# One expert kernel: batch 6's rows for expert 0 placed by one-hot products, a group of value products moved behind the last scores, the last scaling split between two engines

## The chip, the core and the metric

The kernel runs on one core of a Trainium2 chip. The metric is device time in microseconds (us) of one execution; the median of the runs is compared. The engines are TensorE (PE in the profile; its weight loads are PEld), VectorE (DVE), ScalarE (ACT), GpSimd (POOL) and SyncE (SP, which here only issues DMAs).

## What is computed

A transformer layer on 8 batches of 256 tokens of width 128: attention of 16 heads of width 8 behind a layer norm, then, behind another layer norm, a mixture of 8 experts (two per token, at most 384 tokens each). The reference, cut to what matters:

```python
x = x + attention(layernorm(x))           # rotary embedding, 16 heads, softmax
xf = layernorm(x).reshape(2048, 128)
probs = softmax(xf @ w_router)            # 8 experts
gate, eidx = top_k(probs, 2)
gate = gate / sum(gate)
oh = one_hot(eidx, 8).reshape(2048 * 2, 8)
pos = cumsum(oh, axis=0) - 1              # a token's slot within its expert
posk = sum(pos * oh, axis=-1)
keep = posk < 384                         # capacity
expert_in[e, slot] += xf * keep           # 8 x 384 rows
h = relu(expert_in @ w1 + b1)
y = (h @ w2 + b2)[eidx, slot]
x = x + sum(y * gate)
```

## The kernel before, in words

**Stages.** Attention goes batch by batch. Step s (from -1 on) computes scores and softmax of batch s, head by head (h = 0 to 15), while the maxima for the next batch, the output projection and second layer norm of batch s - 1, and the routing of batch s - 2 are laid between the heads. Each engine runs its instructions in the order in which they are written, and waits at semaphores; nothing is reordered. So a waiting instruction holds all that stands behind it on its engine.

**One head** on PE is `attend(s, h)`: the score products (L420; in steps before the last also products for the next batch's maxima, L425). ACT takes the exponential into one of eight buffers P (L706, `probs`). `values(b, n)` (L457) multiplies four heads' probabilities by the values, for n = 0 to 3. `spin` (L376) is a product of zeros whose result nobody reads; it keeps PE busy.

**Behind attention** a batch b goes through `o_transpose` (PE, L471), `normalise` (DVE, L934, L936), `on_transpose` (L478), `copy_on` (ACT, L759), `project_out` (L493, L496), `norm2_stats` (DVE, L947, L950), `deviation2` (POOL, L1155, L1156, L1176, L1177), `shift_norm2` (DVE, L927), `norm2` (ACT, L740: two tiles of 128 tokens, written into the rows `pay`), `xn2_transpose` (L503), `copy_xn2`, `router` (L509), `choose` (DVE, L956 to L962: the two experts), `positions` (PE, L517 to L521: running counts), and `place` (DVE, L973 to L989), whose last instruction, L989, says that a batch's destination slots are ready (`slot_ok`).

**Dispatch.** `dispatch(b)` on POOL (L1191) then scatters the batch's rows to the array `rows` in device memory, ordered by expert, by four indirect DMAs: two for the first choice (c = 0, tiles 0 and 1), two for the second (c = 1). For batch 6 two of them stand ahead of batch 7's `deviation2` and two behind it. SP loads an expert's 384 rows back with `load_expert(e, done)` (L346).

**Expert 0 is an exception.** Its rows are loaded early (semaphore `first_in`), as soon as batches 0 to 6 are in `rows`, and batch 7's rows are added without going through memory: DVE's `first_places` (L1050 to L1061) compares each token's slot in expert 0 with the numbers 1 to 384, which gives a 128 x 384 matrix of zeros and ones per tile, and PE multiplies the rows by it (L643) into the PSUM bank in which the loaded rows are transposed by the identity (L647). So `dispatch(7)` must not write expert 0's rows before that early load has read them, and waits for `first_in`:

```python
                if b == BATCHES - 1:
                    pool.wait_ge(first_in, 16)
```

and the load waits for both parities' counts of dispatched batches, batch 6's among them:

```python
            sp.wait_ge(sent[0], 16 + 16 * TILES * TOPK * BATCHES // 2)
            sp.wait_ge(sent[1], 16 + 16 * TILES * TOPK * (BATCHES // 2 - 1))
            load_expert(0, first_in)
```

Expert 1 has no such path: its rows are loaded when all of batch 7 is dispatched, and `gather(1)` (PE, L636) waits for them. The experts then follow each other on PE: L656, L657, L660 for the first layer, L674 for the second. Results are scattered (POOL, L1280), read back and merged.

## Time and profile before

| what | us |
|---|---|
| median of 3 runs (range) | 241.12 (240.76 to 241.6) |
| the profiled execution | 241.6 |
| its span, first to last instruction | 239.8 |
| PE busy | 215.4 (90%) |
| DVE busy | 173.9 (73%) |
| ACT busy | 127.6 (53%) |
| POOL busy | 122.5 (51%) |

The profile shows one execution, the slowest of the three; 1.8 us of its time lie outside the span. All starts below are microseconds from the span's start. Attention with its routing fills the span up to about 178 us, the experts follow to about 222 us, and the merge ends it. Fp32 products stand in the trace as two passes, so that one product of the code is "x2" there; transposes are one pass.

### The profile page before, as it was taken

The page shows a single profiled execution, that of the slowest core. Times are in us where ns is not written, and L with a number is a line of the kernel's source. Part 1 is how long each engine was busy: PE and PEld are TensorE (multiplying, and loading weights), DVE is VectorE, ACT ScalarE, POOL GpSimd, SP SyncE. Part 2 cuts the span into 40 slices and gives each one's busy share as a digit, 9 for nine tenths or more (in the row PEclk, how much of TensorE's full clock was granted, in tenths as well). Part 3 has the DMA queues.
Part 4 walks back from the last instruction along what each step waited for, and adds up shares of the span by engine and source line. Part 5 has one row for each costly group of instructions (what it writes and reads, how often), then busy time and mean ns, then how long its engine had stood idle before and what let it go on. Part 6 is the DMA issues. An engine that isn't in the chain of part 4 may idle for free.

```text
span 239.8 us, 5260 instructions
## 1 busy us (share of the span) xinstructions
PE 215.4 (90%) x1817; PEld 147.0 (61%) x1817; DVE 173.9 (73%) x500; ACT 127.6 (53%) x272; POOL 122.5 (51%) x200
## 2 busy tenths in 40 slices
PE   7899988999999999999998999989978999999134
PEld 2455664566656757656665666654447899999122
DVE  4888897788899899898997992454334677787134
ACT  7242877576677766866867777662302333331001
POOL 6767773061627727628547073543542477557400
PEclk9999999999999999999999999999999999999957
DMA  7434182517227237049153041200013611101196
GB/s 221 100 93 141 35 298 84 149 28 213 74 85 198 81 116 218 29 127 283 42 161 106 5 129 31 88 22 5 4 34 96 175 44 47 44 37 53 47 322 203
DMA packets 28603, 25.58 MB, mean 107 GB/s; under 512 B 3443, under 2 KB 23945, under 8 KB 28576
## 3 DMA queue, kind: packets, MB, share of 16 engines
q1 hardware_dynamic: 24384, 18.27, 26.2%
q0 software_dynamic: 2240, 4.97, 5.9%
q10 hardware_dynamic: 1952, 1.99, 2.6%
q8 instruction: 15, 0.25, 0.5%
q14 instruction: 12, 0.10, 0.1%
HBM read 10.56 MB, written 8.64 MB: 80 GB/s over the span
## 4 chain that ended last, share of the span: by engine, by line
PE 64%; DVE 10%; ACT 8%; DMA 8%; issue 5%; POOL 3%; SPq 1%; ACTq 0%; POOLq 0%; DVEq 0%
PE bank L420 15%; PE bank L457 10%; PE bank L674 8%; PE bank L388 7%; DVE negmax L920 4%; PE bank L376 4%; DMA P<-pairs 3%; ACT P L706 3%; PE bank L425 2%; PE bank L656 2%; PE bank L660 2%; DMA QK<-rows 2%; PE bank L657 2%; PE bank L487 2%; PE bank L414 2%
## 5 line engine op out<-in xcount | busy, mean ns | idle before, releaser
L920 DVE TENSOR_REDUCE negmax<-bank 128x2 f32<-128x512 f32 x128 | 82.7, 695 | 6.9 <-PE bank L425 6.4
L706 ACT ACTIVATE P<-bank 128x512 f32<-128x512 f32 x128 | 71.9, 592 | 29.2 <-PE bank L420 28.0
L420 PE MATMUL bank<-QK 64*128 64x256 f32 x256 | 53.1, 314 | 1.7 <-ACT P L706 1.3
L425 PE MATMUL bank<-QK 62*128 62x256 f32 x256 | 52.9, 314 | 0.0
L420 PEld LDWEIGHTS bank<-QK 64*128 64x128 f32 x256 | 35.5, 185 | 22.7 <-issue 11.9
L1191 POOL DMA_INDIRECT rows<-pay,dest x32 | 32.0, 1000 | 25.3 <-DVE pay L989 10.5
L425 PEld LDWEIGHTS bank<-QK 62*128 62x128 f32 x256 | 35.3, 185 | 3.5 <-DVE negmax L920 1.5
L457 PE MATMUL bank<-P,VA 128*32 128x256 f32 x512 | 34.3, 385 | 1.5 <-ACT P L706 1.5
L1280 POOL DMA_INDIRECT pairs<-P,token x24 | 23.5, 981 | 10.5 <-issue 6.2
L376 PE MATMUL bank<-idle 128*128 128x512 bf16 x93 | 27.1, 404 | 1.2 <-DVE one L992 1.2
L674 PE MATMUL bank<-w2s,P 128*128 128x128 f32 x192 | 23.3, 276 | 0.1
L674 PEld LDWEIGHTS bank<-w2s,P 128*128 128x128 f32 x192 | 22.3, 192 | 0.5 <-DVE P L1103 0.5
L856 ACT ACTIVATE P<-bank,b1s 128x384 f32<-128x384 f32 x16 | 9.3, 582 | 22.3 <-PE bank L660 22.3
L1200 POOL TENSOR_SCALAR mparts<-negmax 128x16 fp32r<-128x16 f32 x16 | 3.3, 204 | 34.6 <-DVE negmax L920 34.6
L457 PEld LDWEIGHTS bank<-P,VA 128*32 128x32 f32 x512 | 13.4, 109 | 11.8 <-ACT P L706 3.1
L388 PE MATMUL bank<-xT,W 128*128 128x256 f32 x64 | 17.6, 402 | 0.3 <-ACT xT L716 0.3
L903 DVE SCALAR_TENSOR_TENSOR rot<-bank,W,C 128x256 f32<-128x256 f32 x32 | 13.9, 478 | 4.5 <-PE bank L388 4.3
L376 PEld LDWEIGHTS bank<-idle 128*128 128x128 bf16 x93 | 9.3, 103 | 11.8 <-issue 3.9
L257 POOL TENSOR_TENSOR rope<-rot 128x512 f32<-128x512 f32 x7 | 8.9, 1275 | 9.1 <-DVE rot L903 9.1
L1103 DVE TENSOR_SCALAR P<-bank,b1s 128x384 f32<-128x384 f32 x16 | 9.9, 616 | 5.1 <-PE bank L660 5.0
L388 PEld LDWEIGHTS bank<-xT,W 128*128 128x128 f32 x64 | 11.0, 189 | 3.7 <-ACT xT L716 1.2
L731 ACT ACTIVATE P<-xin,shift,rstd 128x128 f32<-128x128 f32 x16 | 6.7, 482 | 10.4 <-DVE shift L895 10.4
(142 smaller groups left out, 344.1 us busy)
## 6 DMA issues: line engine op xcount, KB each, us to landing
QK<-parts SPq DMA_DIRECT2D x48, 128.0 KB
w1s<-w SPq DMA_DIRECT2D x8, 256.0 KB, 4.5
w2s<-w SPq DMA_DIRECT2D x8, 256.0 KB, 5.1
pairs<-blank SPq DMA_DIRECT2D x4, 512.0 KB
QK<-rows SPq DMA_DIRECT2D x9, 195.0 KB, 3.8
rows<-blank POOLq DMA_DIRECT2D x2, 780.0 KB, 5.2
xin<-x SPq DMA_DIRECT2D x8, 128.0 KB, 3.6
P<-pairs SPq DMA_DIRECT2D x4, 256.0 KB, 5.4
```

The source lines that it names most:

```text
L376: mm(ps[:, 0:cols], idle[:, 0:128], idle[:, 0:cols], start=True, stop=True)
L388: i = mm(ps[:, T * n:T * n + T], W[:, c:c + 128], xT[:, b], start=True, stop=True)
L420: return mm(score_ps[h % 2][:, T * t:T * t + T], q[head_rows(b), h, 1, 128 * t:128 * t + 128], q[head_rows(b), h, 0, :], start=True, stop= ...
L425: return mm(max_bank(b * HEADS + h)[:, T * t:T * t + T], q[used, h, 0, 128 * t:128 * t + 128], q[used, h, 1, :], start=True, stop=True)
L457: i = mm(pv_ps[32 * j:32 * j + 32, T * grp:T * grp + T], VA[:, b % 2, c + 32 * j:c + 32 * j + 32], P[:, (4 * n + j) % 8, T * t:T * t + T], ...
L674: last = mm(ye[:, 128 * t:128 * t + 128], hT[:, c, 128 * t:128 * t + 128], w2s[:, e, c], start=(c == 0), stop=(c == CHUNKS - 1))
L706: fn(P[:, h % 8], score_ps[h % 2][:], ACT.Exp, scale=float(HD) ** -0.5).then_inc(prob_ok, 1)
L903: i = V.scalar_tensor_tensor(out=into[:, n], in0=ps[:, T * n:T * n + T], scalar=W[:, W_BIAS + first + n:W_BIAS + first + n + 1], in1=C[:, ...
L920: V.tensor_reduce(negmax[:, h // HALF, :, h % HALF], max_bank(g)[:].rearrange("p (t k) -> p t k", t=TILES), axis=AX.X, op=ALU.max, negate= ...
L1103: V.tensor_scalar(hT[:, c], bank[c][:, 0:CAPACITY], b1s[:, e, c:c + 1], 0.0, ALU.add, ALU.max).then_inc(hV_ok, 1)
L1191: G.indirect_dma_start(out=rows, out_offset=bass.IndirectOffsetOnAxis(ap=dest[:, p, t, c:c + 1], axis=0), in_=pay[:, p, c, t], in_offset=N ...
L1280: G.indirect_dma_start(out=pairs, out_offset=bass.IndirectOffsetOnAxis(ap=token[:, e, t:t + 1], axis=0), in_=yg[:, e % 2, t], in_offset=No ...
```

## The change

Three edits. First, batch 6's rows for expert 0 are placed by one-hot products too: the early load now takes batches 0 to 5 alone, so that `dispatch(6)` is what waits for `first_in`, and `dispatch(7)` no longer does. `first_places` is split into `first_slots(b)` and `first_places(b)`, run for both batches, and PE's `place_first(6)` with the identity products of the loaded rows stands where twelve spins stood. Second, in the last attention step `values(7, 2)`, the values of heads 8 to 11, moves from behind head 13 to behind head 15, `positions(6)` and `exp_gap(6)` move behind all heads, the spins of heads 2 and 14 go, and the copy of half of O moves from head 14 to head 12. Third, tile 1 of batch 7's last scaling is done by DVE, tile 0 by ACT as before.

```diff
-        place_of = [old_p[:, c:c + CAPACITY] for c in (1536, 3456)]
+        place_of = [[old_p[:, c:c + CAPACITY] for c in columns] for columns in ((0, CAPACITY), (1536, 3456))]
...
@@ SP @@
-            sp.wait_ge(sent[0], 16 + 16 * TILES * TOPK * BATCHES // 2)
-            sp.wait_ge(sent[1], 16 + 16 * TILES * TOPK * (BATCHES // 2 - 1))
+            for p in range(2):
+                sp.wait_ge(sent[p], 16 + 16 * TILES * TOPK * (BATCHES // 2 - 1))
             load_expert(0, first_in)
-            sp.wait_ge(sent[1], 16 + 16 * TILES * TOPK * BATCHES // 2)
+            for p in range(2):
+                sp.wait_ge(sent[p], 16 + 16 * TILES * TOPK * BATCHES // 2)
             load_expert(1, xe_in[1])
@@ PE @@
-                    if s == BATCHES - 1 and h in (1, 2, 3, 9, 11, 12, 13, 14):
+                    if s == BATCHES - 1 and h in (1, 3, 9, 11, 12, 13):
                         spin(bank[5], 1)
...
-                    if s == BATCHES - 1 and h == 15:
-                        positions(s - 1)
...
-                    if h == at(s, 15, 13) and live(s):
+                    if h == 15 and live(s):
                         values(s, 2)
+            def place_first(b, first, final):
+                for t in range(TILES):
+                    pe.wait_ge(place_of_ok, TILES * (b - (BATCHES - 2)) + t + 1)
+                    i = mm(psB[:, 0:CAPACITY], pay[:, b % 2, 0, t, 0:D], place_of[b % 2][t],
+                           start=(first and t == 0), stop=(final and t == TILES - 1))
+                return i
             last = BATCHES - 1
+            positions(last - 1)
             values(last, 3)
...
             project_out(last)
-            spin(bank[0], 12)
+            pe.wait_ge(mT_ok, 2 * BATCHES)
+            pe.wait_ge(v_ok, BATCHES)
+            place_first(last - 1, True, False)
+            pe.wait_ge(first_in, 16)
+            for n in range(SLOT_TILES):
+                mm(psB[:, 128 * n:128 * n + 128], xe[:, 0, n, 0:D], ident, start=False, stop=False)
+            spin(bank[0], 2)
             xn2_transpose(last)
...
             positions(last)
-            spin(bank[0], 9)
+            spin(bank[0], 8)
...
-            pe.wait_ge(first_in, 16)
-            for t in range(TILES):
-                pe.wait_ge(place_of_ok, t + 1)
-                i = mm(bank[4][:, 0:CAPACITY], pay[:, last % 2, 0, t, 0:D], place_of[t], start=(t == 0),
-                       stop=(t == TILES - 1))
-                if t == 0:
-                    for n in range(SLOT_TILES):
-                        mm(bank[4][:, 128 * n:128 * n + 128], xe[:, 0, n, 0:D], ident, start=False, stop=False)
-            i.then_inc(xeT_ps, 1)
+            place_first(last, False, True).then_inc(xeT_ps, 1)
@@ ACT @@
-                for t in range(TILES):
+                for t in range(TILES if b < BATCHES - 1 else 1):
                     i = fn(pay[:, b % 2, 0, t, 0:D], xin[:, b, t], ACT.Identity, bias=shift2[:, t:t + 1],
...
-                    if s == BATCHES - 1 and h == 15:
-                        exp_gap(s - 1)
...
-                    if s == BATCHES - 1 and h == 14:
+                    if s == BATCHES - 1 and h == 12:
                         copy_o_last(0)
             last = BATCHES - 1
+            exp_gap(last - 1)
             second_rows(last - 1)
@@ DVE @@
             place(last - 1)
+            first_slots(last - 1)
             normalise(last)
+            first_places(last - 1)
             norm2_stats(last)
             shift_norm2(last)
+            dve.wait_ge(shift2_ok, BATCHES)
+            dve.wait_ge(x1_ok, BATCHES)
+            V.tensor_scalar(pay[:, last % 2, 0, 1, 0:D], xin[:, last, 1], rstd2[:, 1:2], shift2[:, 1:2],
+                            ALU.mult, ALU.add).then_inc(xn2_half, 1)
             choose(last)
             place(last)
-            for t in range(TILES):
-                first_places(t)
+            first_slots(last)
+            first_places(last)
@@ POOL @@
-                if b == BATCHES - 1:
+                if b == BATCHES - 2:
                     pool.wait_ge(first_in, 16)
```

How the instructions then stand. On PE, from head 13's scores of the last step on, before (L420 scores, L509 the router's products, L457 values, L376 a spin, L517 to L521 `positions(6)`):

```order
L420 MATMUL bank<-QK 128x256 [waits prob_ok]
L420 MATMUL bank<-QK 128x256
L509 MATMUL bank<-W,xn2T 128x8 [waits xn2T_ok]
L509 MATMUL bank<-W,xn2T 128x8
L457 MATMUL bank<-P,VA 32x256 [waits prob_ok]
L457 MATMUL bank<-P,VA 32x256 x7
L376 MATMUL bank<-idle 128x512
L420 MATMUL bank<-QK 128x256 [waits prob_ok]
L420 MATMUL bank<-QK 128x256
L420 MATMUL bank<-QK 128x256 [waits prob_ok]
L420 MATMUL bank<-QK 128x256
L517 MATMUL bank<-seen,every 128x8 [waits chosen_ok]
```

and in the change, from the same place (each line number is larger by 1 to 5):

```order
L421 MATMUL bank<-QK 128x256 [waits prob_ok]
L421 MATMUL bank<-QK 128x256
L512 MATMUL bank<-W,xn2T 128x8 [waits xn2T_ok]
L512 MATMUL bank<-W,xn2T 128x8
L421 MATMUL bank<-QK 128x256 [waits prob_ok]
L421 MATMUL bank<-QK 128x256
L421 MATMUL bank<-QK 128x256 [waits prob_ok]
L421 MATMUL bank<-QK 128x256
L458 MATMUL bank<-P,VA 32x256 [waits prob_ok]
L458 MATMUL bank<-P,VA 32x256 x7
L522 MATMUL bank<-seen,every 128x8 [waits chosen_ok]
```

The group L457 (now L458) and a spin went from between head 13 and head 14 to behind head 15, without the spin, and `positions(6)` follows it. Further on PE, behind the output projection of batch 7, before (L503 transposes the scaled rows):

```order
L496 MATMUL bank<-W,OT 128x128 [waits OT_ok]
L496 MATMUL bank<-W,OT 128x128
L376 MATMUL bank<-idle 128x512 x12
L503 MATMUL bank<-C,pay 128x128 [waits hit_ok,xn2_ok]
L503 MATMUL bank<-C,pay 128x128
```

and in the change (L618 is `place_first(6)`, L636 the identity products):

```order
L497 MATMUL bank<-W,OT 128x128 [waits OT_ok]
L497 MATMUL bank<-W,OT 128x128
L618 MATMUL bank<-P,pay 128x384 [waits place_of_ok,v_ok,mT_ok]
L618 MATMUL bank<-P,pay 128x384 [waits place_of_ok]
L636 MATMUL bank<-C,QK 128x128 [waits first_in]
L636 MATMUL bank<-C,QK 128x128 x2
L377 MATMUL bank<-idle 128x512 x2
L506 MATMUL bank<-C,pay 128x128 [waits xn2_half,hit_ok,xn2_ok]
L506 MATMUL bank<-C,pay 128x128
```

The twelve spins became two one-hot products, three identity products and two spins, with waits for `place_of_ok` and `first_in` ahead of the transposes. On POOL the last dispatches, of batch 6 (L1191, two of its four), batch 7's `deviation2`, batch 6's other two, and batch 7, before:

```order
L1191 DMA rows<-pay,dest 3072x130 [waits slot_ok]
L1191 DMA rows<-pay,dest 3072x130
L1155 TENSOR_SCALAR rstd<-mv 128x2 [waits sent1,stats2_ok]
L1156 TENSOR_TENSOR rstd<-rstd,minus_half 128x2 [waits pool_chain]
L1176 CAST pay<-tok 128x4
L1177 TENSOR_SCALAR tok<-tok 128x4 [waits pool_chain]
L1191 DMA rows<-pay,dest 3072x130 [waits rows2_ok,slot_ok]
L1191 DMA rows<-pay,dest 3072x130
L1191 DMA rows<-pay,dest 3072x130 [waits first_in,slot_ok]
L1191 DMA rows<-pay,dest 3072x130
L1191 DMA rows<-pay,dest 3072x130 [waits rows2_ok]
```

and in the change, the same stretch:

```order
L1211 DMA rows<-pay,dest 3072x130 [waits first_in,slot_ok]
L1211 DMA rows<-pay,dest 3072x130
L1175 TENSOR_SCALAR rstd<-mv 128x2 [waits sent1,stats2_ok]
L1176 TENSOR_TENSOR rstd<-rstd,minus_half 128x2 [waits pool_chain]
L1196 CAST pay<-tok 128x4
L1197 TENSOR_SCALAR tok<-tok 128x4 [waits pool_chain]
L1211 DMA rows<-pay,dest 3072x130 [waits rows2_ok,first_in,slot_ok]
L1211 DMA rows<-pay,dest 3072x130
L1211 DMA rows<-pay,dest 3072x130 [waits slot_ok]
L1211 DMA rows<-pay,dest 3072x130
L1211 DMA rows<-pay,dest 3072x130 [waits rows2_ok]
```

The order is the same; the wait for `first_in` moved from the first dispatch of batch 7 to that of batch 6, ahead of `deviation2` (the name also stands at batch 6's second pair).

## Rows read from the trace of the kernel before

**Rows 1.** The chain that ended last, 134 to 151: start, duration, what.

```profile
146.29 0.21 PE bank L376
...
149.84 0.01 PE bank L517
...
150.02 0.98 PE bank L457 x13
```

**Rows 2.** The same chain, 156 to 186.

```profile
158.28 0.54 PE bank L509 x4
158.82 1.00 PE bank L457 x16
...
160.14 0.44 PE bank L420 x2
...
162.11 1.07 PE bank L457 x16
...
169.79 1.07 POOL rows L1191
...
173.32 2.38 DMA QK<-rows
...
176.52 0.34 POOL rows L1191
...
180.35 2.10 DMA rows<-pay,dest
...
182.47 2.55 DMA QK<-rows
```

**Rows 3.** Timeline of DVE, 160 to 176; in brackets idle before and its releaser.

```profile
163.17 0.16 DVE L989 TENSOR_TENSOR pay<-pay,e 128x2 f32<-128x2 f32 x1
164.38 0.36 DVE L934 RECIPROCAL rsum<-bank 128x32 f32<-128x32 f32 x1 [1.05 <-PE bank L471]
...
166.91 0.50 DVE L947 BATCH_NORM_STATS2 stats<-bank 128x6 f32<-128x128 f32 x2 [1.72 <-PE bank L496]
...
174.16 0.15 DVE L989 TENSOR_TENSOR pay<-pay,e 128x2 f32<-128x2 f32 x1
...
174.61 0.75 DVE L1061 TENSOR_SCALAR P<-number,first_slot 128x384 f32<-128x384 f32 x2
```

**Rows 4.** Timeline of POOL, 155 to 180.

```profile
158.03 0.98 POOL L1191 DMA_INDIRECT rows<-pay,dest  x1 [0.30 <-issue]
...
164.10 0.99 POOL L1191 DMA_INDIRECT rows<-pay,dest  x1 [4.34 <-DVE pay L989]
...
167.78 0.19 POOL L1155 TENSOR_SCALAR rstd<-mv 128x2 f32<-128x2 f32 x1 [1.41 <-DVE mv L950]
```

**Rows 5.** Timeline of ACT, 160 to 176.

```profile
161.46 0.60 ACT L706 ACTIVATE P<-bank 128x512 f32<-128x512 f32 x1
...
169.07 0.88 ACT L740 ACTIVATE pay<-xin,shift,rstd 128x128 f32<-128x128 f32 x2 [0.96 <-DVE shift L927]
```

**Rows 6.** Timeline of PE, 164 to 186.

```profile
166.71 2.75 PE L376 MATMUL bank<-idle 128*128 128x512 bf16 x12
...
175.93 0.88 PE L643 MATMUL bank<-P,pay 128*128 128x384 f32 x2 [1.05 <-DMA QK<-rows]
...
177.97 0.59 PE L376 MATMUL bank<-idle 128*128 128x512 bf16 x2
...
185.06 0.55 PE L636 MATMUL bank<-C,QK 128*128 128x128 f32 x3 [0.76 <-DMA QK<-rows]
```

**Rows 7.** Busy time by stretch: PE, PEld, DVE, ACT, POOL, granted clock, DMA share, GB/s.

```profile
170.00:176.00 6.00, 4.91 (x31) 2.31 (x31) 3.11 (x23) 0.90 (x3) 1.84 (x2) 1.00 0.15 37
```

**Rows 8.** One line of SP, the loads of expert rows (L346).

```profile
DMA to landing us min/median/max: 2.4/3.8/5.2
```

**Rows 9.** Timeline of all engines, 194 to 196.

```profile
194.48 0.42 DVE L1068 CAST QK<-w1s 128x512 fp32r<-128x512 f32 x1
194.66 1.08 POOL L1280 DMA_INDIRECT pairs<-P,token  x1 [0.30 <-issue]
```

More of the change, by code:

```diff
@@ L210, in build @@
         out_sent = sem("out_sent")
-        number_ps, number_ok, first_in, first_slot_ok, place_of_ok = (
-            sem(n) for n in ("number_ps", "number_ok", "first_in", "first_slot_ok", "place_of_ok"))
+        number_ps, number_ok, first_in, first_slot_ok, place_of_ok, xn2_half = (
+            sem(n) for n in ("number_ps", "number_ok", "first_in", "first_slot_ok", "place_of_ok", "xn2_half"))
         dve_chain, pool_chain = sem("dve_chain"), sem("pool_chain")
@@ L849, in _ @@
                 act.wait_ge(xeT_ps, e + 1)
-                fn(xeT[:, j, 0], bank[4][:, 0:CAPACITY], ACT.Copy).then_inc(xeT_ok, 1)
+                fn(xeT[:, j, 0], (bank[4] if e else psB)[:, 0:CAPACITY], ACT.Copy).then_inc(xeT_ok, 1)
                 if e == 0:
@@ L1046, in _, with first_slots, first_places @@
                         shift_norm2(s - 1)
[L1048 to L1062 removed]
+            def first_slots(b):
+                p, turn = b % 2, 2 * (b - (BATCHES - 2))
+                V.tensor_tensor(in_first[:, p], onehot[:, :, 0, 0], onehot[:, :, 1, 0], ALU.add
+                                ).then_inc(first_slot_ok, 1)
+                dve.wait_ge(first_slot_ok, turn + 1)
+                V.scalar_tensor_tensor(
+                    out=first_slot[:, p].unsqueeze(2),
+                    in0=psC[:, POS:POS + EXPERTS * TILES].rearrange("p (t e) -> p t e", e=EXPERTS)[:, :, 0:1],
+                    scalar=1.0, in1=in_first[:, p].unsqueeze(2), op0=ALU.add, op1=ALU.mult
+                ).then_inc(first_slot_ok, 1)
+            def first_places(b):
+                p, turn = b % 2, 2 * (b - (BATCHES - 2))
+                dve.wait_ge(first_slot_ok, turn + 2)
+                dve.wait_ge(pv_ok, 4 * BATCHES)
+                dve.wait_ge(number_ok, SLOT_TILES)
+                for t in range(TILES):
+                    V.tensor_scalar(place_of[p][t], number[:], first_slot[:, p, t:t + 1], 1.0, ALU.is_equal, ALU.mult
+                                    ).then_inc(place_of_ok, 1)
             def split_w1(e):
@@ L1074, in split_x @@
                 dve.wait_ge(xeT_ok, e + 1)
-                V.tensor_tensor(xeT[:, j, 1], bank[4][:, 0:CAPACITY], xeT[:, j, 0].bitcast(fp32), ALU.subtract
+                V.tensor_tensor(xeT[:, j, 1], (bank[4] if e else psB)[:, 0:CAPACITY], xeT[:, j, 0].bitcast(fp32), ALU.subtract
                                 ).then_inc(xelo_ok, 1)
```

25 lines of the change are left out of this document (8 added, 17 removed).

## Prediction

> **What bounds the kernel now.** I read the chain that ended last first, over the stretch that the change touches [rows 1, 2]. Up to 160.6 us it is PE nearly without a break: head after head of scores, the values in between. Then it leaves PE. The last values (`values(7, 3)`) start at 162.11 [rows 2], although PE, with two heads of 0.44 from 160.14 on and `positions(6)`'s 0.18 behind them [rows 2, 1], had been free since 161.2: they wait for the last exponential, which ACT began only at 161.46 [rows 5]. From there the chain runs through batch 7's normalisation and `deviation2` (POOL, 167.78 [rows 4]), and then it follows batch 6, not batch 7: POOL issues batch 6's second choices from 169.79 on, their last row lands just ahead of 173.32, SP loads expert 0's rows in 2.38 us, and only at 176.52 does POOL issue batch 7's first dispatch. The four issues end in a last one at 180.35 which needs 2.10 us to land, the load of expert 1 takes 2.55 us [rows 2], and `gather(1)` starts on PE at 185.06 after PE stood idle for 0.76 us [rows 6]. From there to the end the experts follow each other on PE, and nothing that they wait for comes at a fixed time: whatever moves 185.06 moves the end by as much.
>
> The DVE rows show what that costs. Batch 7's slots are ready at 174.16 + 0.15 = 174.31 [rows 3]. What POOL needs from such an event to its first dispatch is in the same trace for batch 6: ready at 163.17 + 0.16 = 163.33 [rows 3], dispatch at 164.10 with no other wait [rows 4], so 0.77 us. Batch 7 could start at 175.08; it starts at 176.52.
>
> **Part 1: `dispatch(7)` no longer waits for `first_in`.** It becomes bound by its own slots: 176.52 - 175.08 = 1.44 us gained. The wait goes to `dispatch(6)`, so what is late next must be looked at. The early load now needs batches 0 to 5: batch 5's last issue stands at 158.03 [rows 4] and lands 2.10 later by [rows 2], at 160.13, about when the last scores are done. With the load's 2.38 to 2.55 us [rows 2] `first_in` comes at 162.6. Batch 6's slots came at 163.33 and come about 1 us earlier in part 2, so both reach POOL at about the same time, and batch 6's first two issues run from about 163.3 to 165.8 (two times 0.98 plus a gap of 0.30 [rows 4]). Behind them in POOL's queue stands `deviation2(7)`, which started at 167.78 and comes 1.4 to 1.5 us earlier: 166.3. Half a microsecond of slack; the wait costs nothing while that cover lasts, and beyond it one for one.
>
> The added work. DVE: `first_slots(6)` (two instructions; 174.61 - 174.31 = 0.30 us for both by [rows 3]) goes into the 1.05 us that DVE idles before the reciprocal, and `first_places(6)` (0.75 us) into the 1.72 us before the statistics [rows 3]. In both gaps the idle time is left over, since what DVE waits for there comes from PE and shifts with everything else; without the cover they would cost 0.30 and 0.75. PE: two one-hot products and three identity products take 177.97 - 175.93 = 2.04 us [rows 6] where they stand now; moved and with two spins of about 0.23 (2.75 / 12 [rows 6]) they fill 2.5 us. They replace twelve spins of 2.75 us, behind which PE still idled until the scaled rows came. So nothing is added. Without the spins' cover it would be 2.0 us. Behind the slots of batch 7 only batch 7's own products are left for PE. Expert 0 gets ready as early as before against its slots or a little earlier, but `gather(1)` waits for expert 1's rows in any case, 0.76 us [rows 6], and that wait stays as long as the dispatch sets the end.
>
> **Part 2: the last attention step.** From the router's products (158.28) to `values(7, 3)` (162.11) PE takes 3.83 us [rows 2]. In the new order stand there: the router 0.54, the scores of heads 14 and 15, 0.44 each, `values(7, 2)` 1.00 [rows 2], and `positions(6)` 150.02 - 149.84 = 0.18 [rows 1]. Sum 2.60. Is the last exponential done by then? Head 15's scores end 1.4 us behind the start of the router, at 159.7, and the exponentials of heads 14 and 15 take 0.60 each [rows 5], one behind the other from 159.3: the last is done at 160.5, and the values start at 160.9. PE sets it. Gain 3.83 - 2.60 = 1.23 us. From both sides: at least 0.9, if ACT is 0.3 late after the copy that now stands behind head 12; at most 1.5, if PE overlaps the small products.
>
> The spin of head 2 stands in the unbroken PE stretch, 0.21 us [rows 1]; I take the 0.21, with nothing as the other end (if ACT or DVE sets one of the later heads). Head 14's spin is inside the 3.83 already.
>
> **Part 3: the scaling split.** ACT took 0.88 us for two tiles of batch 7 [rows 5], 0.44 each; since two that follow each other may overlap a little, I count 0.40 as saved. DVE has nothing else to do there, and 128 x 128 elements cannot take it longer than the 0.42 us that it has for 128 x 512 [rows 9]. So the gain lies between nothing (DVE's own wait for the shift before it is long) and 0.44. It acts on batch 7's slots, since transposes, router, choice and positions follow from it in a row.
>
> **Sum.** 1.44 + 1.23 + 0.21 + 0.40 = 3.28 us on the time of `gather(1)`. The profiled execution took 241.6, which gives 238.3. It is 0.48 above the median of the runs, so for the median 241.12 - 3.28 = 237.8.
>
> **A row and a rule on DVE and POOL.** In the new order `first_places(7)` runs on DVE from 0.30 to 1.05 us behind the slots [rows 3], and batch 7's first dispatch starts 0.77 behind them, so they overlap; before, POOL was waiting then. The nearest row has a DVE copy from 194.48 to 194.90 across the start of an indirect DMA at 194.66, which took 1.08 instead of 0.98 us [rows 9, 4]: 0.1 us. I take nothing to 0.1. The Trainium skill (SBUF — State Buffer, § Who interferes with whom) says that a copy or `tensor_scalar` of VectorE in a two-port mode locks GpSimd out of its SBUF ports for its whole length, so that it cannot write descriptors. By that rule POOL would go on only at 1.05 instead of 0.77: 0.3 us, and the sum would be 3.0 and the median 238.1. The row bears out a third of it.
>
> **Rivals.**
> 1. *The front part does not move.* ACT or `first_in` holds the last values or the last statistics where they are, and only parts 1 and 3 count: 1.44 + 0.40 = 1.84, time 239.3. For it: ACT's queue got a copy in head 12, and the gap before it is short. Against it: ACT idles for most of the last heads, and in the present trace `values(7, 3)` waits for an exponential that was itself waiting for scores behind other PE work. Chance 12%.
> 2. *DVE holds POOL until `first_places(7)` ends.* The first dispatch of batch 7 then goes on 1.05 us behind the slots instead of 0.77 [rows 3], 0.3 us less gain, 238.1. Its page is the one named above. The row of 0.1 us speaks for a part of it, and none shows the whole; it lies inside the first case's range and has 10% of the first case's 78.
> 3. *Slower: the early load comes late and holds POOL's queue.* The longest of the nine loads took 5.2 us instead of 2.4 [rows 8]. Issued at 160.1 such a load lands at 165.3, the first two dispatches of batch 6 end at 168.4, and `deviation2(7)` is 2.1 us late: gain 1.2, time 239.9. For a time above the present one the load would need more than 2.4 + 0.5 + 3.3 = 6.2 us. Against it: the 5.2 belongs to a train of nine loads, this one is alone. Chance of any loss from it 5%, of more than the gain 2%.
> 4. *Slower: PE's clock drops.* Twelve spins and three more go. Over 170 to 176 us PE was busy for 4.91 of 6.00 us, with a gap of 1.05, and the granted clock was 1.00, that is 2.4 GHz [rows 6, 7]; the new stretches have shorter gaps than that. If it fell to 1.2 GHz, each microsecond of back-to-back products would cost one more; from 3.3 us on it decides. 3%.
> 5. *The change does nothing* (the end is set elsewhere): only if the 0.76 us wait before `gather(1)` were no wait for the dispatch; the chain says that it is. 2%.
>
> **How the numbers follow.** The forecast together with rival 2 has 78% and its own range of 237.1 (the upper bounds 1.44 + 1.5 + 0.21 + 0.44 make 3.6, and 0.4 is for the scatter of the runs) to 238.6; rival 1 reaches to 239.3, 3 to 239.9. The range 237.0 to 239.4 leaves out most of rivals 3, 4 and 5. A measurement of this kernel cannot tell less than 0.3%, 0.7 us, from no change. Faster by more: 78 + 12 + 3 from rival 3 = 93%. Within it: 3%. Slower: 4%.
>
> **What would show it.** Right, if the changed profile has the last values 1.2 to 1.5 us earlier, at about 160.7; the first dispatch of batch 6 near 163.3 and released by the early load or the slots; `deviation2(7)` without POOL busy up to its start; one scaling on ACT and one on DVE side by side; batch 7's first dispatch 0.8 us behind L999 (the former L989) and not behind a load; `gather(1)` at about 181.8, still after an idle moment that ends with a DMA. Wrong, if POOL runs dispatches without a gap from 163 into `deviation2`, if the first dispatch of batch 7 takes over 1.1 us or starts later than 0.8 behind the slots, if PE's wait before `gather(1)` is gone (then PE sets the end), or if the granted clock is below 1.00 between 163 and 185 us.

## The result and the profile after

The changed kernel took 239.18 us (median of 4 runs, 238.41 to 240.48) against 241.19 us for the kernel before (4 runs): ratio 0.9897, 95% interval 0.9857 to 0.9938. Repeated later with 12 runs beside 17 of before, it was 239.76 against 242.02, ratio 0.9898 (0.9872 to 0.9924). (One run each of the changed kernel and of the first experiment was slow and is left out of medians and ratios.) So it is faster by 1.0%: 2.5 us by the ratios, 2.0 and 2.3 by the medians. The first median lies inside the forecast range of 237.0 to 239.4, near its upper end, and every one of these gains is short of the forecast of 3.3.

The profiled execution took 240.48 us with a span of 238.7, 1.1 less than before. Its rows that answer to [rows 2 to 6] follow. PE from the last scores to the counts of batch 7 (start, duration, engine, line, operation; in brackets the idle time before and what ended it):

```profile
157.81 0.61 PE L512 MATMUL bank<-W,xn2T 128*128 128x8 f32 x4
...
160.31 1.07 PE L458 MATMUL bank<-P,VA 128*32 128x256 f32 x16
...
168.93 0.44 PE L506 MATMUL bank<-C,pay 128*128 128x128 f32 x2 [1.47 <-ACT pay L749]
...
170.41 2.29 PE L377 MATMUL bank<-idle 128*128 128x512 bf16 x5
172.50 0.21 PE L522 MATMUL bank<-seen,every 128*128 128x8 bf16 x1
```

The last values start at 160.31 instead of 162.11 [rows 2], and no bracket stands there: PE no longer waits for an exponential. From the router's products (L512) to them are 2.50 us. But the transposes of batch 7's scaled rows (L506) wait 1.47 us, and the five spins behind the router take 2.29 us where the spins have about 0.23 each in [rows 6].

POOL over the dispatches:

```profile
164.76 0.99 POOL L1211 DMA_INDIRECT rows<-pay,dest  x1 [5.39 <-DMA QK<-rows]
166.06 0.97 POOL L1211 DMA_INDIRECT rows<-pay,dest  x1 [0.30 <-issue]
167.09 0.19 POOL L1175 TENSOR_SCALAR rstd<-mv 128x2 f32<-128x2 f32 x1
...
175.07 1.11 POOL L1211 DMA_INDIRECT rows<-pay,dest  x1 [3.59 <-DVE pay L999]
176.49 0.97 POOL L1211 DMA_INDIRECT rows<-pay,dest  x1 [0.30 <-issue]
```

Batch 6's first dispatch is released at 164.76 by the early load. Batch 7's `deviation2` (167.09) follows its second dispatch with no idle time: POOL was the one that was late. The first dispatch of batch 7 is released by the slots (L999), as the change meant it, and takes 1.11 us.

DVE: the statistics of batch 7, its shift, its half of the scaling, and batch 7's slots:

```profile
165.10 0.50 DVE L957 BATCH_NORM_STATS2 stats<-bank 128x6 f32<-128x128 f32 x2 [1.06 <-PE bank L497]
...
168.12 0.16 DVE L937 SCALAR_TENSOR_TENSOR shift<-mv,rstd 128x2 f32<-128x2 f32 x1 [2.24 <-POOL rstd L1176]
168.32 0.35 DVE L1109 TENSOR_SCALAR pay<-xin,rstd,shift 128x128 f32<-128x128 f32 x1
...
174.14 0.16 DVE L999 TENSOR_TENSOR pay<-pay,e 128x2 f32<-128x2 f32 x1
```

ACT's half of the scaling:

```profile
168.38 0.49 ACT L749 ACTIVATE pay<-xin,shift,rstd 128x128 f32<-128x128 f32 x1 [2.08 <-DVE shift L937]
```

The same two places in the kernel before, on DVE and PE:

```profile
168.81 0.16 DVE L927 SCALAR_TENSOR_TENSOR shift<-mv,rstd 128x2 f32<-128x2 f32 x1 [1.12 <-POOL rstd L1156]
...
170.00 0.44 PE L503 MATMUL bank<-C,pay 128*128 128x128 f32 x2 [0.53 <-ACT pay L740]
```

The statistics start at 165.10, 1.81 us earlier than before [rows 3]; the shift only 0.69 earlier. The two halves of the scaling run side by side and the transposes start 0.81 us behind the start of the shift. Before these were 170.00 - 168.81 = 1.19, so the split gives 0.38. Batch 7's slots are ready at 174.30, as in the kernel before.

The chain that ended last shows the early load itself:

```profile
159.94 3.99 DMA QK<-rows
...
181.19 2.58 DMA QK<-rows
...
183.81 0.33 PE bank L654
```

It is issued at 159.94, as forecast, and takes 3.99 us instead of 2.38. The last load takes 2.58, and `gather(1)` starts at 183.81 instead of 185.06, only 1.25 us earlier.

Why the early load takes so long is in the view of the DMA engines from 159.9 to 164 us (40 slices; a digit is the busy share of the 16 engines in tenths; then bytes per queue, with the number of packets and their share):

```profile
DMA  0000000000946799894100000000000000000000
GB/s 0 0 0 0 0 0 0 0 0 0 231 127 188 223 284 279 259 283 137 51 5 0 0 0 0 10 10 5 10 10 10 10 20 20 15 0 0 0 0 0
...
q1 hardware_dynamic: 400, 0.20, 18.4%
q8 instruction: 1, 0.02, 2.3%
...
QK<-rows SPq DMA_DIRECT2D x1, 195.0 KB, 4.0
```

Of the 400 packets 375 are through by 162. The last slices show a trickle of 5 to 20 GB/s. Beside the load one packet of an instruction fetch (q8) takes 2.3% of 16 engines over 4.1 us, 1.5 us of one engine; the 25 packets that came after 162 are one engine's share of the load (400 / 16). So the reading is that the engine with the fetch got to its share late; the view does not name the engines. The same load in the kernel before, at 173.32:

```profile
DMA  0000000000000000527849699999994200000000
...
QK<-rows SPq DMA_DIRECT2D x1, 195.0 KB, 2.4
```

It has a compact hump and no trickle, and no fetch. But the trace of the kernel before has a fetch at the place to which the load was to move. Its DMA engines from 159.9 to 164:

```profile
GB/s 0 0 0 0 0 0 0 0 0 0 0 160 0 0 0 0 0 0 0 0 0 0 0 0 0 0 0 0 0 80 0 0 0 0 0 0 0 0 0 0
...
q8 instruction: 1, 0.02, 2.0%
```

The one packet starts at 161.1 and takes 1.3 us (2.0% of 16 engines over 4.1 us), inside the stretch from 160.1 to 162.6 in which the prediction placed the early load. So the collision could have been read off before the change was made.

And why the spins are long is in the busy time by microsecond of the changed kernel (columns as in [rows 7], the granted clock third from the end):

```profile
168.00:169.00 1.00, 0.07 (x1) 0.08 (x2) 0.51 (x2) 0.49 (x1) 0.44 (x3) 1.00 0.00 0
...
171.00:172.00 1.00, 1.00 (x4) 0.30 (x2) 0.52 (x5) 0.51 (x2) 0.48 (x1) 0.50 0.00 0
```

From 168 to 169 PE is nearly idle; by 171 the granted clock is 0.50, that is 1.2 GHz, until about 173.6. The choice of batch 7 was ready at 171.55, and `positions(7)` stood behind the stretched spins until 172.50.

### The profile page after: what moved, and what is told of

Read it like the earlier page. It is cut to its first block, busy times and chain, and to the rows that moved or that the text cites. A ratio compares the mean times of both kernels' runs of the same rounds, so it can differ in the third digit from the quotient of the medians.

```text
span 238.7 us, 5251 instructions
## 1 busy us (share of the span) xinstructions
PE 215.6 (90%) x1808; PEld 147.2 (62%) x1808; DVE 175.0 (73%) x505; ACT 127.2 (53%) x271; POOL 123.0 (52%) x200
## 4 chain that ended last, share of the span: by engine, by line
PE 63%; DVE 9%; DMA 8%; ACT 7%; issue 6%; POOL 4%; POOLq 0%; ACTq 0%; SPq 0%; DVEq 0%
PE bank L421 13%; PE bank L458 8%; PE bank L683 8%; PE bank L389 7%; DVE negmax L930 4%; PE bank L377 4%; PE bank L426 3%; DMA QK<-rows 3%; POOL rows L1211 2%; ACT P L715 2%; PE bank L665 2%; PE bank L669 2%; DMA P<-pairs 2%; PE bank L666 2%; DMA rows<-pay,dest 2%
## 5 line engine op out<-in xcount | busy, mean ns | idle before, releaser
L458 PE MATMUL bank<-P,VA 128*32 128x256 f32 x512 | 34.3, 385 | 0.5 <-ACT P L715 0.4
L377 PE MATMUL bank<-idle 128*128 128x512 bf16 x80 | 26.1, 440 | 1.2 <-DVE one L1002 1.2
L458 PEld LDWEIGHTS bank<-P,VA 128*32 128x32 f32 x512 | 13.4, 109 | 10.8 <-ACT P L715 2.0
L377 PEld LDWEIGHTS bank<-idle 128*128 128x128 bf16 x80 | 8.5, 110 | 11.1 <-issue 5.2
L665 PE MATMUL bank<-QK 128*128 128x384 f32 x32 | 11.5, 358 | 0.7 <-ACT QK L860 0.6
```

The source lines that it names most:

```text
L377: mm(ps[:, 0:cols], idle[:, 0:128], idle[:, 0:cols], start=True, stop=True)
L458: i = mm(pv_ps[32 * j:32 * j + 32, T * grp:T * grp + T], VA[:, b % 2, c + 32 * j:c + 32 * j + 32], P[:, (4 * n + j) % 8, T * t:T * t + T], ...
L665: mm(h, w1p[:, j, 0, cols], xeT[:, j, 0], start=True, stop=False)
```

## The experiments

Theory A: two things took from the gain. The early load collides with an instruction fetch, lands 1.3 us late and holds `deviation2(7)` through POOL's queue; and the idle moments of PE that are left let its clock fall in part of the executions. Rivals: the clock falls whatever the gaps are; one of the parts gave less than forecast; the load is slow at this place by itself.

### Eight spins ahead of the transposes

```diff
-            spin(bank[0], 2)
+            spin(bank[0], 8)
             xn2_transpose(last)
```

> The changed kernel with eight spins instead of two ahead of the transposes of batch 7's scaled rows. Theory A (the early load lands 1.4 us late, POOL's queue holds deviation2(7), PE then idles 1.47 us, and PE's clock falls to 1.2 GHz over the five spins ahead of positions(7), which take 2.15 instead of 1.07 us): the six spins fill the gap, the granted clock over 170 to 176 us is 1.00, positions(7) start right behind the choice, the slots of batch 7 come 0.95 us earlier than in the changed kernel's profile, and the median is 0.3 to 1.0 us below 239.2. deviation2(7) is still late, at 167.1. Rival B (the clock falls for another reason than this gap, or what holds the slots is not the slow spins): clock and time as in the changed kernel.

Measured: 239.87 us (11 runs), ratio 0.9898 (0.9863 to 0.9934). PE:

```profile
168.88 0.44 PE L506 MATMUL bank<-C,pay 128*128 128x128 f32 x2
...
171.44 0.18 PE L522 MATMUL bank<-seen,every 128*128 128x8 bf16 x1
```

`positions(7)` (L522) comes at 171.44 instead of 172.50, right behind the choice, and batch 7's slots at 173.19, 1.1 us earlier. But the ratio is that of the changed kernel: no gain. Busy time by stretch:

```profile
170.00:176.00 6.00, 5.49 (x31) 2.41 (x30) 3.11 (x23) 0.89 (x3) 2.85 (x4) 1.00 0.02 4
...
185.00:192.00 7.00, 7.00 (x43) 6.90 (x42) 3.48 (x7) 1.92 (x4) 4.31 (x14) 0.76 0.32 92
```

The clock held over 170 to 176 us and fell at another place, from 185 us on, behind PE's wait for expert 1's rows. So theory A was right on the slots and missed the time: a fall can come at two places. `gather(1)` starts at 182.85 in this profile.

### `deviation2(7)` ahead of batch 6's dispatches

```diff
-                    dispatch(s - 2, (0,))
                     deviation2(s - 1)
-                    dispatch(s - 2, (1,))
+                    dispatch(s - 2)
```

> The changed kernel with deviation2(7) ahead of all four dispatches of batch 6 on POOL, so that it no longer stands behind the wait for the early load. Theory A: deviation2(7) starts at 165.95, as soon as its statistics are there, 1.1 us earlier; PE's gap ahead of the transposes shrinks to 0.4 us and the clock stays at 1.00; batch 7's slots come at about 172.3 instead of 174.3. Batch 6's four dispatches then run from about 167.4 to 172.3, and batch 7's start at 172.6 to 173.1 instead of 175.07: median 237.0 to 237.8. Rival B (the clock falls anyway, since spins went): slots at 173.2, median 238.2. Rival C (the early load is not what held the kernel): 239.2.

Measured: 238.59 us (6 runs), ratio 0.9861 (0.9819 to 0.9903). POOL and PE:

```profile
165.99 0.19 POOL L1175 TENSOR_SCALAR rstd<-mv 128x2 f32<-128x2 f32 x1 [6.60 <-DVE mv L960]
...
173.20 1.04 POOL L1211 DMA_INDIRECT rows<-pay,dest  x1 [0.30 <-issue]
```

```profile
167.82 0.44 PE L506 MATMUL bank<-C,pay 128*128 128x128 f32 x2 [0.34 <-ACT pay L749]
...
181.93 0.55 PE L654 MATMUL bank<-C,QK 128*128 128x128 f32 x3 [1.01 <-DMA QK<-rows]
```

`deviation2` starts at 165.99, at its statistics and 1.10 us earlier; PE's gap ahead of the transposes is 0.34 instead of 1.47; `gather(1)` starts at 181.93, 1.9 us earlier than in the changed kernel's first profile. About 1.0 of these 1.9 is the slow clock of that profile: against a profile of the changed kernel without it (182.77, below) 0.84 is left. The place and the time of `deviation2` are as theory A had them, and the dispatch comes 0.1 us behind its range. The median stayed above its 237.0 to 237.8, though the kernel before took 242.11 in this comparison, 0.9 more than in the first one: against that the gain is 3.4 us by the ratio. The interval still overlaps the changed kernel's.

One thing limits this profile: its early load took only 2.8 us. The fetch began at about 161.9 here, 1 us later than in the changed kernel, when over three quarters of the load's packets had gone; with the old order `deviation2` might have been on time too. The profile that shows the order's effect is that of "Both mends" below, which has the same order on POOL beside a load of 4.0 us.

### The edits of the last attention step alone

Edit: the PE and ACT lines of the second edit of the change on the kernel before, nothing else.

> The kernel before with the edits of the last attention step alone (values of heads 8 to 11, positions(6) and exp_gap(6) behind the last scores, two spins less, the O copy two heads earlier). The changed kernel's profile has the last values 1.80 us earlier than before. If nothing absorbs it, gather(1) and the end move by 1.8 us: median 239.4. If the early load or the clock absorbs a part also without the other edits: 240 to 241.

Measured: 240.19 us (6 runs), ratio 0.9913 (0.9879 to 0.9947), 2.1 us by the ratio and 1.9 by the medians. POOL:

```profile
165.91 0.19 POOL L1153 TENSOR_SCALAR rstd<-mv 128x2 f32<-128x2 f32 x1 [1.10 <-DVE mv L948]
...
174.81 0.98 POOL L1189 DMA_INDIRECT rows<-pay,dest  x1 [4.54 <-DMA QK<-rows]
```

`deviation2` is 1.87 us earlier than before, and batch 7's first dispatch, still behind the load that waits for batch 6, 1.71; `gather(1)` is 1.59 earlier (183.47). The expected 239.4 stood for a gain of 1.8 from the 241.19 of the first comparison; here the kernel before took 242.11. The part carries through nearly whole.

### The early load held back

```diff
+            sp.wait_ge(Otr_ok, BATCHES)
             load_expert(0, first_in)
```

> The changed kernel with the early load of expert 0's rows issued only after the transposes of batch 7's O, about 162.6 us instead of 159.94. Theory A (the load took 3.99 us because at 160.97 an instruction fetch occupied one of the 16 DMA engines for 1.5 us and 25 of the load's 400 packets waited behind it): issued behind that fetch it takes 2.4 to 2.6 us, as the same load in the kernel before (2.38), and lands at 165.1; deviation2(7) comes 1.1 us later than in the changed kernel, median 239.5 to 240.5. Rival (the load is slow by itself at this place, whatever goes on beside it): it takes 4.0 us again, lands at 166.6, and the median is 241 or more.

Measured: ratio 1.0000 (0.9968 to 1.0032), 242.18 us. The DMA engines from 162.7 to 165.3, and POOL:

```profile
DMA  0000000000000000957399468999997410000000
...
QK<-rows SPq DMA_DIRECT2D x1, 195.0 KB, 2.5
```

```profile
166.03 0.99 POOL L1212 DMA_INDIRECT rows<-pay,dest  x1 [6.55 <-DMA QK<-rows]
...
168.36 0.19 POOL L1176 TENSOR_SCALAR rstd<-mv 128x2 f32<-128x2 f32 x1
```

Issued at 162.75, with its packets behind the fetch, the load takes 2.5 us and has no trickle: the rival, that the load is slow in this part of the program by itself, falls. It lands 1.3 us later than in the change, and `deviation2` follows with 168.36, 1.27 later, one for one. The time missed its 239.5 to 240.5. Beside the 1.3 us there is the clock: PE now idles for 2.62 us ahead of the transposes, and all 10 executions have a mean clock of 0.972 or less, five of them below 0.97. That these two make up the whole loss is not shown.

### Batch 6's placing and the moved wait alone

Edit: the changed kernel with the second and the third edit undone.

> The changed kernel with the edits of the last attention step and the split of the scaling undone: only batch 6's one-hot placing and the moved wait are left. By the sum of the prediction the first dispatch of batch 7 follows the slots by 0.77 us, which stay at 174.3, so the end moves by 1.44 us less 0.13 for the longer first dispatch: ratio 0.995. Theory A adds: the early load takes 4.0 us again (the instruction fetch falls at the same place of PE's program), lands at 164.1, batch 6's first two dispatches end at 167.2, and deviation2(7), due at 167.78, is not delayed. Rival (the early load costs by itself also without the other edits): deviation2(7) later than 168.3, ratio above 0.998.

Measured: 240.61 us (12 runs), ratio 0.9949 (0.9920 to 0.9977), 1.2 us. POOL:

```profile
164.64 0.99 POOL L1205 DMA_INDIRECT rows<-pay,dest  x1 [4.78 <-DMA QK<-rows]
...
167.87 0.19 POOL L1169 TENSOR_SCALAR rstd<-mv 128x2 f32<-128x2 f32 x1 [0.89 <-DVE mv L958]
...
175.18 1.12 POOL L1205 DMA_INDIRECT rows<-pay,dest  x1 [2.92 <-DVE pay L997]
```

The early load ends late enough to hold batch 6's first dispatch (164.64), but `deviation2` has 0.89 us of idle time before it. As expected: without the second edit the cover holds. The load itself was expected to take 4.0 us again and took 2.9. It was issued at 160.93, a microsecond later, so that the fetch was mostly over when the packets began (159.9 to 164.5; the fetch is the 142):

```profile
GB/s 0 0 0 0 0 0 0 0 0 0 0 142 0 0 0 0 0 27 72 90 86 136 271 280 344 240 118 32 23 18 71 0 0 0 0 0 0 0 0 0
```

### POOL's order and spins ahead of `gather(1)`

```diff
                 if e == 0:
+                    spin(bank[0], 4)
                     gather(1)
```

with the edit on POOL of the second experiment.

> The changed kernel with deviation2(7) ahead of batch 6's dispatches, and with four spins ahead of gather(1), where PE idled for 1.0 us in that version. Theory A on the clock (it falls in some executions after idle moments of PE like the one ahead of gather(1), as in the profile of the version with eight spins, where it was at 1.2 GHz from 185.5 to 188.6): runs no longer spread up to 240.6 but stay within 1 us, median 238.3 or less, ratio 0.984 to 0.987. Rival (the spread has another cause): spread and median as without the four spins, 238.6 with one run in six above 240.

Measured: 238.86 us (238.21 to 239.79, 6 runs), ratio 0.9876 (0.9838 to 0.9913). The spread shrank below 1.6 us, not within 1, and the median did not fall. One of six executions still had a mean clock of 0.970. Inconclusive by itself.

### The split of the scaling alone

Edit: the third edit of the change on the kernel before.

> The kernel before with the split of the last scaling alone. The changed kernel's profile has 0.81 us from the start of the shift to the transposes where before had 1.19: so 0.38 us less to batch 7's slots. But in the kernel before, the first dispatch of batch 7 waits for the early load, which hangs on deviation2 and batch 6's rows and not on the slots: the end does not move, ratio 1.000, and the wait behind the slots grows from 2.2 to 2.6 us. Rival (the slots hold the end also there): ratio 0.998.

Measured: 241.99 us (12 runs), ratio 1.0005 (0.9976 to 1.0033). POOL:

```profile
176.40 0.97 POOL L1200 DMA_INDIRECT rows<-pay,dest  x1 [4.44 <-DMA QK<-rows]
```

Batch 7's first dispatch still waits for the load. The split is worth nothing until the slots are what the dispatch waits for. The profiled execution has a fall of the clock, from about 187.5 to 190.9, though PE has no idle time ahead of the transposes in it; it waits for 1.51 us ahead of expert 0's products and for 0.88 ahead of `gather(1)`.

### The comparison with two inputs

```diff
-                    V.tensor_scalar(place_of[p][t], number[:], first_slot[:, p, t:t + 1], 1.0, ALU.is_equal, ALU.mult
+                    V.tensor_tensor(place_of[p][t], number[:], first_slot[:, p, t:t + 1].to_broadcast([128, CAPACITY]),
+                                    ALU.is_equal)
```

> The changed kernel with the comparison of first_places written as a tensor_tensor with two inputs instead of a tensor_scalar with one. Theory (the first dispatch of batch 7 took 1.11 instead of 0.97 us, with 1.42 instead of 1.28 us to the next, because the one-input comparison runs in a mode that keeps GpSimd from writing descriptors): with two inputs it takes 0.97 to 0.99 us and the next follows after 1.28 us. Rival (any DVE work beside it, or the place behind a wait, makes it longer): 1.11 again.

Measured: one execution, 239.47 us, so its time says nothing. DVE and POOL:

```profile
174.44 1.07 DVE L1075 TENSOR_TENSOR P<-number,first_slot 128x384 f32<-128x384 f32 x2
174.93 0.96 POOL L1211 DMA_INDIRECT rows<-pay,dest  x1 [2.54 <-DVE pay L999]
```

The dispatch took 0.96 instead of 1.11 us, as expected; the comparisons 1.07 instead of 0.75 for both. It is one profile, and "Both mends" below contradicts it.

### The changed kernel again

No edit.

> The changed kernel again, unaltered, with more runs, because its first comparison had four runs, two of them at a mean clock of 0.971. By the pieces: part 1 alone gave 1.2 us, part 2 alone 2.1, part 3 takes 0.38 off the slots, together 3.7; theory A takes 1.1 of it for the late early load: 2.6 us, ratio 0.989. Rival (nothing is lost between the parts): ratio 0.985. In the profile the early load takes 4.0 us again and deviation2(7) starts right behind batch 6's second dispatch.

Measured: ratio 0.9898, as said above. The early load took 4.1 us, and `deviation2` (167.16) followed the second dispatch without idle time, as expected. PE in this profile, and busy time:

```profile
168.99 0.44 PE L506 MATMUL bank<-C,pay 128*128 128x128 f32 x2 [1.55 <-ACT pay L749]
...
182.77 0.55 PE L654 MATMUL bank<-C,QK 128*128 128x128 f32 x3 [0.88 <-DMA QK<-rows]
```

```profile
185.00:192.00 7.00, 7.00 (x43) 6.90 (x42) 3.58 (x7) 1.98 (x4) 3.77 (x15) 0.76 0.40 114
```

Here the clock held ahead of `positions(7)`, behind a gap of 1.55 us, `gather(1)` starts 2.29 us earlier than in the kernel before, and the clock fell behind it. A mean clock of 0.972 or less marks an execution with such a fall: of the 14 profiles five have it, and these five, and no other, have a stretch at 0.50 between 160 and 200 us. Of the changed kernel's 16 executions in both comparisons 9 had it; of 74 executions of the kernel before 18 did.

This parts the two losses. Without a fall the changed kernel had a median of 239.45 (5 executions) and the kernel before 241.96 (14): a gain of 2.5 us. With one it had 240.55 (6) against 243.30 (3). So most of the shortfall against 3.3 is there when the clock holds. What a fall costs differs: 1.1 us here, 1.3 to 1.8 in the four comparisons of the kernel before, 2.2 with the eight spins. The same sorting gives 3.3, 3.0, 3.2 and 3.0 us for the four versions with POOL's order changed, and 2.5, 2.6 and 2.8 for the three without (this one, the eight spins, both gaps filled).

### Both mends

Edit: POOL's order of the second experiment and the comparison with two inputs.

> The changed kernel with deviation2(7) ahead of batch 6's dispatches and the comparison with two inputs: the two mends that the runs point to. Theory A: the 1.1 us behind the late load come back, of which POOL, busy with batch 6's four dispatches until 172.9, lets about 0.9 through; the first dispatch of batch 7 takes 0.97 us instead of 1.04. Ratio 0.983 to 0.986, and 0.003 to 0.005 below that of the unaltered changed kernel beside it. Rival (the order on POOL makes no difference to the end): both the same.

Measured: 239.03 us (6 runs), ratio 0.9887 (0.9842 to 0.9933): not told apart from the changed kernel beside it, and short of the expected 0.983 to 0.986.

```profile
166.02 0.19 POOL L1175 TENSOR_SCALAR rstd<-mv 128x2 f32<-128x2 f32 x1 [6.59 <-DVE mv L960]
...
172.65 1.03 DVE L1075 TENSOR_TENSOR P<-number,first_slot 128x384 f32<-128x384 f32 x2
173.24 1.29 POOL L1211 DMA_INDIRECT rows<-pay,dest  x1 [0.30 <-issue]
```

The early load took 4.0 us in this profile, and `deviation2` still starts at its statistics, at 166.02 instead of 167.09: this is what shows that the wait ahead of it was the loss. `gather(1)` starts at 182.20.

Here the dispatch took 1.29 us, with the same two-input comparison. One difference to the profile above is when things started: there the dispatch began about when the second comparison did, here POOL came out of a train of dispatches and the second comparison was already running. So that form is no mend, and what holds POOL is not only the one-input mode. The Trainium skill (SBUF — State Buffer, § Who interferes with whom) says that a two-input operation contends only with GpSimd's reads, and that the one that starts first decides who blocks. In both profiles the first comparison was running when the dispatch started, and only one of the dispatches was long, so the order of starts alone does not part them; why they differ stays open.

### PE's gaps filled

```diff
-            spin(bank[0], 2)
+            spin(bank[0], 8)
             xn2_transpose(last)
...
                 if e == 0:
+                    spin(bank[0], 4)
                     gather(1)
+                    spin(bank[0], 2)
```

> The changed kernel with PE's idle moments filled: eight spins instead of two ahead of the last transposes, four ahead of gather(1), two behind it; POOL's order as in the change, so the early load still holds deviation2(7). Theory on the clock (PE's idle moments of 1.5 us ahead of the transposes and about 0.9 us ahead of gather(1) are what lets the clock fall in 9 of 16 executions of the changed kernel, at some 1.6 us each): at most 2 of 12 runs have a mean clock of 0.972 or less, the runs scatter by under 1.5 us, median ratio 0.988 to 0.990. Rival (the falls do not hang on these gaps): half of the runs at 0.971 again, scatter 3 us, ratio 0.990.

Measured: 239.12 us (238.75 to 240.22, 6 runs), ratio 0.9871 (0.9832 to 0.9910), scatter 1.5 us; none of 6 executions had a mean clock below 0.977. The rival, that the falls do not hang on these gaps, has half of the runs at 0.971 and falls.

### POOL's order and the gaps filled

Edit: POOL's order of the second experiment, four spins ahead of the transposes, four ahead of and two behind `gather(1)`.

> The same spins (four instead of eight ahead of the transposes, since the gap is smaller there) and deviation2(7) ahead of batch 6's dispatches: the version that the runs point to. Theory A: the profile has deviation2(7) at its statistics, gather(1) 3.0 us earlier than in the kernel before, and few runs with a low clock: ratio 0.985 to 0.987, lower than e11's by 0.002 to 0.004. Rival (the end does not follow gather(1)): ratio as in e11.

Measured: 238.87 us (237.99 to 239.27, 6 runs) beside 241.98, ratio 0.9842 (0.9804 to 0.9881). PE:

```profile
168.38 0.44 PE L506 MATMUL bank<-C,pay 128*128 128x128 f32 x2
...
182.44 0.55 PE L654 MATMUL bank<-C,QK 128*128 128x128 f32 x3
```

No idle time ahead of the transposes or of `gather(1)`, and no execution of 6 below a mean clock of 0.974. It has the lowest ratio of all and is faster than the kernel before by 1.6%; from the changed kernel (0.9898) the intervals do not quite part it. It is 0.003 below the version before it, as expected, though the two intervals overlap. `gather(1)` comes 2.6 us earlier than in the kernel before, not the expected 3.0; but all of this profile's late part stands about 0.6 us later, from batch 5's last dispatch on (158.21 instead of 157.63).

## Why the prediction was right, and where it was too high

| step | forecast, us | measured, us |
|---|---|---|
| part 1, dispatch 0.77 behind the slots | 1.44 | 1.45 (profile); 1.2 alone |
| part 2, up to the statistics | 1.44 | 1.81 (profile); 2.1 alone |
| part 3 | 0.40 | 0.38 |
| early load on time, POOL's cover holds | 0 | -1.12 |
| DVE holds POOL | 0 to -0.1 | -0.13 |
| sum, for `gather(1)` | 3.28 | 2.39 as the sum of these rows |
| `gather(1)` itself | 3.28 | 1.25 (first profile, with the slow spins ahead of the slots); 2.29 (repeat, clock held up to there) |
| PE's clock | no change | falls in 9 of 16 instead of 18 of 74 |

**What bounds the kernel** was read rightly: each of the three waits moved as said, `gather(1)` kept its wait for the rows, and the end went with it. Over executions without a fall of the clock the time gained and the gain of `gather(1)` go together: 2.5 and 2.29 us for the changed kernel, 1.6 and 1.59 for the second edit alone, 1.2 and 1.04 for the first, -0.1 and 0.01 for the third.

**Part 1.** The dispatch waits for the slots and follows them by 175.07 - 174.30 = 0.77 us, the figure forecast. Batch 6's placing cost PE nothing.

**Part 2** was sized a little low: the values came 1.80 us earlier instead of 1.44. From router to values PE took 2.50 instead of 2.60, and the router itself stood 0.40 earlier, twice the removed spin. PE set the pace; ACT was not late. A part of the 0.40 can be chance: in the profile of the split alone, whose attention is that of the kernel before, batch 5's last dispatch stands 0.18 us earlier than in the kernel before.

**The step that failed** is in part 1: the load's price of "2.38 to 2.55 us", by which "`first_in` comes at 162.6", with "half a microsecond of slack" behind it. It came at 163.93. The price of 2.38 was a row of the same load, taken at a place where no instruction fetch ran beside it; here one did, and the trace of the kernel before had it at 161.1 already. It used up the slack, and the rest, 167.09 - 165.97 = 1.12 us, fell on `deviation2(7)` (165.97 is where it would have stood 1.81 us earlier; the version with POOL's order changed has 165.99). In kind this was rival 3, which had 5% with a loss of 2.1 us; but that rival took its price from loads that run beside each other, and this load ran alone. What the experiments show: the load's lateness went through one for one when it was held back, and with `deviation2` taken out from behind the wait it started at its statistics (166.02) beside a load of 4.0 us. That the fetch makes the load long rests on the eleven profiles that have the load at this place. In eight the fetch began with the packets or among them, and the load took 3.7 to 4.2 us; in the other three the fetch was over (2.5), nearly over (2.9) or came when over three quarters of the packets had gone (2.8). No run takes the fetch away and leaves the load where it is.

**The number was helped by luck.** That the time came out inside the range owes something to part 2, which gave 0.37 us more than forecast and hid as much of the loss: an estimate from this, 239.18 + 0.37, is 239.55, outside the range.

**Rival 1** did not come as it stood: the front part moved, but the early load did hold a part of it. **Rival 2** is there with 0.13 us of 0.3. The measured excess by the first dispatch (1.11 against 0.98) is what the row of 0.1 said; by the rule of the Trainium skill (SBUF — State Buffer, § Who interferes with whom) the whole 0.3 would have gone, and the trace does not agree on the size.

**Rival 4**, the clock, was dismissed because "the new stretches have shorter gaps than that", meant against the gap of 1.05 us [rows 6]. They had not: the late load made one of 1.47 us ahead of the transposes, where before had 0.53. Ordered by that gap the kernels read: 2.62 us, 10 of 10 executions with a fall; 1.47, 9 of 16; 0.73 (the first edit alone), 2 of 12; 0.53 (before), 18 of 74; 0.53 (the second edit alone), 0 of 6; 0.34 (POOL's order changed, with either form of the comparison), 3 of 12; none (the third edit alone), 3 of 12; both gaps filled, 0 of 12. The eight spins alone (4 of 12), with 1.10 us of idle time left ahead of `gather(1)`, and the four ahead of `gather(1)` with POOL's order (1 of 6) lie between. The two ends are clear: a long gap gives a fall each time, and with both gaps filled there was none. In between the counts do not follow this one gap, and they need not: of the five profiled falls two came behind the transposes (the changed kernel, the held-back load) and three behind `gather(1)`, two of these in kernels without any gap at the transposes. So it is shown that filling both gaps stops the falls, in 12 executions; how many more falls the late load caused is not.

**Still open:** how much of the difference between the sum (2.4) and the gain (2.5 by the ratio, 2.0 and 2.3 by the medians) is chance, and what exactly decides how long a comparison on DVE holds a dispatch (0.96 to 1.29 us).

## What to carry to other kernels

When a wait is moved to an earlier instruction of a queue, the slack is worth what the awaited transfer takes at its new place, not what it took at the old one: look in the old trace at what the DMA engines do in the new stretch, instruction fetches too. If something critical stands behind the wait, put that ahead of it rather than trust half a microsecond. A split or a shortening ahead of a wait that another chain ends gives nothing by itself and its worth once that chain is cut, so price edits together and in the order in which the waits end. If PE is kept busy by empty products, look at each idle moment that an edit opens, and count how often the clock falls, not only the median.

## What the runs showed of the hardware

- Beside an instruction fetch of 1.5 us on the same 16 DMA engines a load of 400 packets took 4.0 us instead of 2.4. 375 packets went at once and 25, one engine's share, came in a trickle behind. Eight profiles with the fetch among the packets have 3.7 to 4.2 us; with the fetch before them or at their end the load took 2.5 to 2.9.
- PE's granted clock fell to 0.50 (1.2 GHz) 1.2 to 2.6 us behind the end of an idle moment of 0.9 to 2.6 us and stayed there for 3.4 us, in five profiles. Such executions were longer by 1.1 to 2.2 us at the median, kernel by kernel (one such execution beside five others: 0.9). Whether it fell differed from one execution to the next of the same kernel.
- A comparison of DVE across the start of an indirect DMA on POOL lengthened its issue from 0.97 to between 1.04 and 1.29 us in all but one profile. Not every long issue is of this kind: the dispatch behind `deviation2` takes 1.07 us in the kernel before too (169.79), where DVE is idle.
